# A pre-norm attention and mixture-of-experts layer: gate logits direct, base in fp32r, x loaded a period sooner, and a new order at both ends

**Trace summary.** One profiled execution on the slowest core, in us unless ns is written; L12 is line 12 of the kernel. 1 busy time (PEld: TensorE's weight loads), 2 busy tenths in 40 slices (PEclk: granted clock), 3 DMA queues, 4 the chain that ended last, 5 costly groups with the idle time before them and its releaser, 6 DMA issues.

```text
span 480.6 us, 18434 instructions
## 1 busy us (share of the span) xinstructions
PE 428.7 (89%) x7731; PEld 303.0 (63%) x7731; DVE 312.8 (65%) x877; ACT 251.6 (52%) x401; POOL 173.8 (36%) x174
## 2 busy tenths in 40 slices
PE   7468896989999899999999999989999998999696
PEld 2223553566766667676757667676767675767486
DVE  5757585756767477857867676856785577547423
ACT  2122332647466663657376655667465736673541
POOL 3730762522434362524344263436253234301000
PEclk9877999899999999999999999999999999999979
DMA  6995110275005610363007500471027300000000
GB/s 205 290 270 158 39 19 3 63 184 113 4 24 156 180 25 3 96 195 89 5 25 204 151 3 27 123 211 26 3 79 191 89 5 24 4 4 1 23 0 23
DMA packets 53617, 40.10 MB, mean 83 GB/s; under 512 B 19573, under 2 KB 51848, under 8 KB 51976
## 3 DMA queue, kind: packets, MB, share of 16 engines
q1 hardware_dynamic: 52648, 38.22, 29.4%
q10 hardware_dynamic: 896, 0.79, 0.5%
HBM read 21.30 MB, written 17.30 MB: 80 GB/s over the span
## 4 chain that ended last, share of the span: by engine, by line
PE 61%; DVE 18%; DMA 7%; ACT 6%; issue 4%; SPq 1%; POOL 1%; ACTq 1%; DVEq 0%; POOLq 0%
PE down L1210 13%; PE up L1198 10%; PE att L1127 6%; DVE neg_max L797 6%; PE score L1109 4%; DVE rsum L835 4%; PE max L1068 3%; PE max L1075 3%; PE score L1103 3%; DMA k_stack<-k_scratch 3%; DMA q_stack<-maxT 2%; PE down L1185 2%; PE att L1149 2%; DVE xn L761 2%; DMA xs<-L_attn_x 2%
## 5 line engine op out<-in xcount | busy, mean ns | idle before, releaser
L601 ACT ACTIVATE probs<-score 128x512 f32<-128x512 f32 (+1 forms) x160 | 83.2, 551 | 76.8 <-PE score L1109 74.0
L797 DVE TENSOR_REDUCE neg_max<-max 128x4 f32<-128x1024 f32 (+3 forms) x86 | 89.4, 1039 | 40.1 <-PE max L1075 40.1
L510 POOL TENSOR_TENSOR p_sum<-p_sum,probs 128x256 f32<-128x256 f32 (+1 forms) x90 | 86.4, 960 | 76.4 <-ACT probs L601 68.5
L1210 PE MATMUL down<-w_sb,hidden 128*128 128x128 f32 x720 | 93.2, 283 | 3.0 <-ACT hidden L615 3.0
L1210 PEld LDWEIGHTS down<-w_sb,hidden 128*128 128x128 f32 x720 | 85.4, 194 | 9.9 <-ACT hidden L615 6.7
L902 DVE SCALAR_TENSOR_TENSOR acc<-down,combine,acc 128x128 f32<-128x128 f32 x180 | 50.6, 344 | 49.3 <-PE down L1210 49.3
L615 ACT ACTIVATE hidden<-up,b_col 128x512 f32<-128x512 f32 x87 | 57.1, 686 | 46.7 <-PE up L1198 46.3
L1127 PE MATMUL att<-probs,v_diag 128*32 128x256 f32 (+7 forms) x1024 | 56.6, 308 | 4.1 <-ACT probs L601 2.6
L510 POOL TENSOR_TENSOR p_sum<-probs 128x896 f32<-128x896 f32 x15 | 31.5, 2099 | 65.9 <-ACT probs L601 65.9
L1127 PEld LDWEIGHTS att<-probs,v_diag 128*32 128x32 f32 x1024 | 37.0, 143 | 23.9 <-issue 14.3
L1109 PE MATMUL score<-q_stack,k_stack 51*32 51x160 bf16 (+7 forms) x2048 | 50.1, 222 | 0.0
(11 more groups left out here) (151 smaller groups left out, 612.1 us busy)
## 6 DMA issues: line engine op xcount, KB each, us to landing
q_stack<-q_scratch SPq DMA_DIRECT2D x7, 896.0 KB, 6.3
k_stack<-k_scratch SPq DMA_DIRECT2D x7, 896.0 KB, 5.8
q_scratch<-q_parts SPq DMA_DIRECT2D x16, 192.0 KB, 2.9
k_scratch<-k_parts SPq DMA_DIRECT2D x16, 192.0 KB, 3.2
xs<-L_attn_x SPq DMA_DIRECT2D x8, 256.0 KB, 3.1
k_scratch<-k_parts SPq DMA_DIRECT2D x16, 128.0 KB, 2.6
v_scratch<-v_tok SPq DMA_DIRECT2D x8, 256.0 KB, 3.5
v_diag<-v_scratch SPq DMA_DIRECT2D x32, 64.0 KB, 2.2
```

The source lines that it names most:

```text
L510: pool.tensor_tensor(total, sofar, new, ALU.add).then_inc(key_sums, 1)
L601: nc.scalar.activation(probs_of(u, 1)[:, 0, :], score_ps[n % 2][:, 0:UNIT_COLS[u]], ACT.Exp, scale=SCALE).then_inc(exps, 1)
L797: nc.vector.tensor_reduce(neg_max[:, b * NQ + qt, :].rearrange("p (f m) -> p f m", f=2)[:, :, hp:hp + n], ps[:, :, 0:n * keys].rearrange(" ...
L1210: last = mm(banks[e % len(banks)][:, t * C:t * C + C], hidden[:, (e * CH + c) % HIDS, t * P:t * P + P], w2_sb[:, e * CH + c, :], start=(c ...
```

**Timings so far.**

| | us |
|---|---|
| median of 3 runs (lowest, highest) | 484.16 (481.14, 486.72) |
| profiled execution: its time, its span | 482.75, 480.6 |
| busy: TensorE, its weight loads, VectorE, ScalarE, GpSimd | 428.7, 303.0, 312.8, 251.6, 173.8 |
| TensorE busy in 100 to 400 us, at granted clock 1.00 | 282.0 of 300 |
| TensorE busy in 0 to 40 us (clock 0.98 in 0 to 20, 0.67 in 20 to 40) | 25.5 of 40 |
| TensorE busy in 440 to 481 us (clock 0.91) | 32.7 of 41 |
| gate matmuls of pair 0 and of pair 6 begin at | 84.88 and 402.42 |
| gate matmuls of pair 7 begin at | 449.15 |

**Task.**

```python
x = x + attention(layernorm(x))        # rotary q, k; causal softmax; projection
# with xn = layernorm(x):
gate_logits = xn @ Wg + bg                         # [tokens, 6]
topk_w, topk_idx = jax.lax.top_k(gate_logits, 2)
combine = sum(one_hot(topk_idx, 6) * softmax(topk_w)[..., None], axis=-2)
h = gelu(xn @ W1[e] + b1[e])                       # erf gelu, for each expert e
y = h @ W2[e] + b2[e]
out = x + sum over e of combine[:, e] * y
```

**Patch.**

- The gate's logits come token by token: x_h and x_l are the weights, and the high and low parts of Wg stand side by side as 16 moving columns. Before, 8 rows of 512 columns were computed, copied with the bias by ScalarE and transposed. The bias is now added on VectorE, with the sum of the halves.
- The base (combine @ b2) is one fp32r matmul per 128 tokens over 70 rows: high parts at 0 and 32, low parts at 64. b2 is loaded three times. VectorE splits combine with two more operations.
- x is loaded three pairs ahead, not two; x_keep is loaded by DMA and not copied by ScalarE.
- Opening: GpSimd's first fill of v_diag waits for xn of pair 1; the splits of W1 and Wg stand behind the first maxima; the constant products (`warm`) are fewer and stand elsewhere; both stacks of pair 1 are loaded behind the shift that carries pair 0's first rows of maxima (before, one ahead and one behind); period 1's first maxima are done in the opening.
- In a period: up 10 stands ahead of the projection; front_v ahead of maxima 2 on VectorE.
- In the last period the down projection of expert 5 stands behind the transposes of x2.
- End: six ups and a down before the gate's result is needed; the down projections use two banks of their own, which the gate does not touch; e^gap is computed on GpSimd by a power; the last down, its weighing and the store go in two halves.

```diff
@@ sync
+            load_again(0)
             front(1)
             values(0, 0)
-            stack(1, 1, which=(0,))
+            sp.wait_ge(base_zero, 2)
+            for n in range(3):
+                sp.dma_start(b2_rows[KB * n:KB * n + E, :], b2).then_inc(loaded_b2, 16)
             shift(0, 0, 0)
-            stack(1, 1, which=(1,))
+            stack(1, 1)
             load_x(2)
+            load_again(1)
             shift(0, 0, 1)
             values(1, 1)
+            load_x(3)
...
@@ gpsimd
             front_third(0)
+            pool.wait_ge(xn_ready, 2)
             zeros(0)
...
+            pool.wait_ge(gate_step, GATE_STEPS * (PAIRS - 1) + 5)
+            pool.tensor_tensor(gap_p[:, :], euler[:, :], gap[:, :], ALU.pow).then_inc(gap_exp, 1)
@@ scalar
-                if prev:
-                    gate_rows(f)
                 first_sums(p, 0)
...
-                if more:
-                    keep_x(p + 1)
...
-            gate_rows(f)
-            gate_exp(f)
             for n in range(NCH):
                 gelu(f, n, banks=last_up)
-                if n == CH - 1:
+                if n == 5:
                     weight_rows(f)
@@ vector
-                nc.vector.tensor_copy(logits[:, :, :], up_ps[1][:, :].rearrange("p (t e) -> p t e", t=TT)[:, :, 0:8]).then_inc(gate_step, 1)
+                both = up_ps[1][:, 0:16 * TT].rearrange("p (t n e) -> p t n e", t=TT, n=2)
+                nc.vector.tensor_tensor(logits_h[:, :, :], both[:, :, 0, :], bg_all[:, None, :].to_broadcast([P, TT, 8]), ALU.add).then_inc(gate_step, 1)
                 dve.wait_ge(gate_step, step + 1)
+                nc.vector.tensor_tensor(logits[:, :, :], both[:, :, 1, :], logits_h[:, :, :], ALU.add).then_inc(gate_step, 1)
...
+                high = combine_hl[:, :, 0:2 * KB].rearrange("p t (n k) -> p t n k", n=2)[:, :, :, 0:E]
+                nc.vector.tensor_copy(high, combine[:, :, None, :].to_broadcast([P, TT, 2, E])).then_inc(comb_high, 1)
+                dve.wait_ge(comb_high, p + 1)
+                nc.vector.tensor_tensor(combine_hl[:, :, 2 * KB:BASE], combine[:, :, :], combine_hl[:, :, 0:E].bitcast(F32),
+                                        ALU.subtract).then_inc(comb_ready, 1)
...
-            dve.wait_ge(w_split, 2)
-            nc.vector.tensor_tensor(wg_l[:, :], wg_f[:, :], wg_h[:, :].bitcast(F32), ALU.subtract).then_inc(w_split, 1)
-            nc.vector.tensor_tensor(w1_l[:, :, :], w1_f[:, :, :], w1_h[:, :, :].bitcast(F32), ALU.subtract).then_inc(w_split, 1)
             maxima(0, 0, 0, NMAX, banks=first_max)
             max_cut(0, 0)
-            maxima(0, 1, 0, NMAX, banks=two_max)
+            maxima(0, 1, 0, 4, banks=two_max)
+            dve.wait_ge(w_split, 2)
+            nc.vector.tensor_tensor(w1_l[:, :, :], w1_f[:, :, :], w1_h[:, :, :].bitcast(F32), ALU.subtract).then_inc(w_split, 1)
+            maxima(0, 1, 4, NMAX, banks=two_max)
...
@@ tensor
-            def gate_rows(p):
+            def gate_logits(p):
                 pe.wait_ge(xl_ready, p + 1)
                 reuse(pe, gelus, NCH * p)
-                for n, (ww, xx) in enumerate(((wg_h, x_h), (wg_h, x_l), (wg_l, x_h))):
-                    last = mm(up_ps[1][0:8, :], ww[:, :], xx[:, :], start=(n == 0), stop=(n == 2))
-                last.then_inc(logitsT_ps, 1)
-
-            def gate_columns(p):
-                pe.wait_ge(logitsT_ready, p + 1)
                 for t in range(TT):
-                    last = nc.tensor.transpose(up_ps[1][:, t * P:t * P + P], logitsT[:, t * P:t * P + P], ident)
+                    for n, xx in enumerate((x_h, x_l)):
+                        last = mm(up_ps[1][:, 16 * t:16 * t + 16], xx[:, t * P:t * P + P], wg_hl[:, :, :].rearrange("p n e -> p (n e)"),
+                                  start=(n == 0), stop=(n == 1))
                 last.then_inc(logits_ps, 1)
...
                 if more:
                     max_rows(p + 1, 0)
+                if prev:
+                    up(f, 10)
                 project(p)
                 if prev:
                     lower(f, 4)
-                    up(f, 10)
                     up(f, 11)
...
-                if prev:
+                if more:
                     lower(f, 5)
                 transpose_x2(p)
+                if not more:
+                    lower(f, 5)
...
-            warm(10)
-            maxima(0, 0, 0, 0, NMAX, banks=first_max)
             warm(6)
+            maxima(0, 0, 0, 0, 3, banks=first_max)
+            warm(4)
+            maxima(0, 0, 0, 3, 4, banks=first_max)
+            warm(3)
...
-            gate_rows(f)
+            gate_logits(f)
             pe.wait_ge(exps, NSP * PAIRS)
             pe.wait_ge(max_done, NMP * PAIRS)
-            up(f, 0, banks=last_up)
-            up(f, 1, banks=last_up)
-            gate_columns(f)
-            up(f, 2, banks=last_up)
-            up(f, 3, banks=last_up)
+            pe.wait_ge(maxT_ready, 2 * PAIRS)
+            for n in range(6):
+                up(f, n, banks=last_up)
+            lower(f, 0, banks=last_down)
             weight_rows(f)
-            up(f, 4, banks=last_up)
+            up(f, 6, banks=last_up)
+            up(f, 7, banks=last_up)
+            lower(f, 1, banks=last_down)
             base(f)
...
```

More of the change, by code:

```diff
@@ L233, in layer_program @@
         last_up = [up_ps[0], *score_ps, max_ps[:, 0, :]]
-        last_down = [down, att]
+        last_down = [att, max_ps[:, 1, :]]
         q_dram = [nc.dram_tensor(f"q_scratch{n}", [2, HALF, HS, TOK], BF16).ap() for n in range(2)]
@@ L307, in layer_program @@
         gap_exp = sem("gap_exp")
+        comb_whole = sem("comb_whole")
+        comb_high = sem("comb_high")
         comb_ready = sem("comb_ready")
+        b2_split = sem("b2_split")
         combT_ps = sem("combT_ps")
@@ L316, in layer_program @@
         weighted = sem("weighted")
+        y_half = sem("y_half")
+        out_half = sem("out_half")
         stored = sem("stored")
-        GATE_STEPS = 9
+        GATE_STEPS = 10
         NSP, NVP, NMP, NKP = 2 * NSU, 2 * NVU, 2 * NMAX, 2 * NKS
-        NC_DMA, NWA_DMA, NW_DMA = 1, 2, 8
+        NC_DMA, NWA_DMA, NW_DMA = 1, 2, 7
         STACK_DMA = 16 * 2
@@ L439, in step @@
                     shift(p + 1, 1 - buf, 0)
+                    load_again(p + 1)
+                if loads:
+                    load_x(p + 3)
                 if prev:
@@ L447, in _ @@
             stack(0, 0, slice(T, TOK), done=late_in)
+            load_again(0)
             front(1)
             values(0, 0)
-            stack(1, 1, which=(0,))
+            sp.wait_ge(base_zero, 2)
+            for n in range(3):
+                sp.dma_start(b2_rows[KB * n:KB * n + E, :], b2).then_inc(loaded_b2, 16)
             shift(0, 0, 0)
-            stack(1, 1, which=(1,))
+            stack(1, 1)
             load_x(2)
+            load_again(1)
             shift(0, 0, 1)
             values(1, 1)
+            load_x(3)
             shift(1, 1, 0)
             for p in range(1, PAIRS):
-                step(p, p % 2, p + 2 < PAIRS, p + 1 < PAIRS, prev=p > 0)
-            store(PAIRS - 1)
-            sp.wait_ge(stored, 16 * PAIRS)
+                step(p, p % 2, p + 3 < PAIRS, p + 1 < PAIRS, prev=p > 0)
+            for hf in range(2):
+                half = slice(TT // 2 * hf, TT // 2 * hf + TT // 2)
+                sp.wait_ge(out_half, hf + 1)
+                sp.dma_start(pair_of(out_pairs, PAIRS - 1)[:, half, :], acc[:, half, :]).then_inc(stored, 16)
+            sp.wait_ge(stored, 16 * PAIRS + 16)
         @block.gpsimd
@@ L629, in weight_rows @@
                 act.wait_ge(combT_ps, p + 1)
-                nc.scalar.activation(combT[:, :], down[0:E, :], ACT.Copy).then_inc(combT_ready, 1)
+                nc.scalar.activation(combT[:, :], down[0:BASE, :], ACT.Copy).then_inc(combT_ready, 1)
             def first_half(p):
@@ L904, in weigh, with step @@
                 last.then_inc(weighted, 1)
-            def step(p, loads, more, prev=True):
+            def step(p, loads, more, prev=True, ahead=False):
                 f = p - 1
-                maxima(p, 1, 0, 1)
+                if not ahead:
+                    maxima(p, 1, 0, 1)
                 if prev:
                     gate_top(f)
-                maxima(p, 1, 1, 2)
+                if not ahead:
+                    maxima(p, 1, 1, 2)
                 if prev:
@@ L916, in step @@
                     front_qk(p + 1, 1)
-                maxima(p, 1, 2, 3)
                 if more:
                     front_v(p + 1)
+                maxima(p, 1, 2, 3)
                 if prev:
@@ L983, in _ @@
             front_v(1)
-            dve.wait_ge(w_split, 2)
-            nc.vector.tensor_tensor(wg_l[:, :], wg_f[:, :], wg_h[:, :].bitcast(F32), ALU.subtract).then_inc(w_split, 1)
-            nc.vector.tensor_tensor(w1_l[:, :, :], w1_f[:, :, :], w1_h[:, :, :].bitcast(F32), ALU.subtract).then_inc(w_split, 1)
             maxima(0, 0, 0, NMAX, banks=first_max)
             max_cut(0, 0)
```

(73 more changed lines are left out.)

118 lines of the change are left out of this document (58 added, 60 removed).

**Forecast.** TensorE was taken to bound the kernel over its middle, busy about 94% of the time between 100 and 400 us. 484.2 less 12 (middle), 6 (opening) and 7 (end) gave 459 us, range 451 to 469.

**After the run.** Faster: a run takes 3.6% less time than it did.

| | before | after |
|---|---|---|
| median, us | 484.04 (481.14 to 486.72, 4 runs) | 468.56 (463.02 to 473.52, 4 runs) |
| ratio of the times, 95% interval | | 0.9635 (0.9534 to 0.9737) |
| profiled execution: time, span | 482.75, 480.6 | 473.52, 471.7 |
| busy: TensorE, VectorE, ScalarE, GpSimd | 428.7, 312.8, 251.6, 173.8 | 426.4, 321.5, 239.3, 175.1 |

The ratio compares the faster executions alone (463.02 and 466.21 us of the changed kernel), since the other two lie over 1.5% above the fastest. The profiled execution of the changed kernel was the slowest of its four; its span is 8.9 us shorter, the medians differ by 15.5.

What follows compares the result with a forecast made beforehand.

Steps and rivals of the forecast that it cites:

- gate and base cost 2.66 us, will cost 1.2, so 1.9 us a pair: Middle: narrow gate matmuls and fp32r base relieve TensorE; with two waits removed, 1.9 us a pair, 12 us over seven.
- The wait at yT: Middle: one up projection put where TensorE waits for yT, counted within the 1.9 us a pair.
- the opening gives 6 us: Opening: xn 4.4 us shorter once GpSimd's fill waits, W1's 1.75 us split behind the first maxima; 6 us taken.
- the other side: Whole kernel: full weight loads, combine waiting for VectorE, low clock in the opening; 490 us, slower by over 1% at 0.02.
- fewer constant products in the chain: Opening: fewer constant products stand on the chain behind the first maxima; part of the 6 us, no size of its own.
- the end gives 7 us: End: TensorE's gap of about 4 us closes, base shrinks, a down projection leaves the path, half the last store goes; 7 us.
- the table load: End: ScalarE's table load of 1.28 us between gate and gelus goes, helping close TensorE's gap of about 4 us.
- the down projection in front of the gate's result: End: a down projection placed before the gate's result helps close TensorE's gap of about 4 us.
- the lowered clock: End: the base, 2.00 us at a lowered clock, shrinks; part of the 7 us.
- the last down projection of the previous pair leaves the path, 2 us: Last period: the previous pair's last down projection leaves the path to x_l, about 2 us of the end's 7.

**Why the prediction held, and where its steps did not.**

The prediction was 459 us, as 12 us off the middle, 6 off the opening and 7 off the end. The time fell from 484.0 to 468.6 us, by 15.5 where 25 were forecast. That is inside the range of 451 to 469, but only by 0.4 us: the opening came out with the wrong sign, the end's part was half of the forecast once the last period is counted with it, and that the number held all the same is partly luck. On another occasion the changed kernel's median was 470.5 us, outside the range, against 486.8 for the kernel before.

**The main cause of what was gained is the middle, where the change takes work and waits off TensorE together**: from the gate of pair 0 to that of pair 6 the trace went from 317.9 to 309.1 us, by 8.8 us; the end gained 6.5, and the opening and the last period lost 3.5 and 2.9. The parts need one another. With the direct gate and the fp32r base alone, a period in the middle stayed at 52.3 us, though TensorE was busy 0.76 us less in each; the time went into a 0.6 us wait for VectorE's v and into waits for the k stack. With v's sum moved ahead of one group of maxima, and up projection 10 moved to where TensorE waited for yT, it fell to 51.3 us. The full change has 51.0. These periods were all at full clock, so their gain is no effect of the clock.

**The step "gate and base cost 2.66 us, will cost 1.2, so 1.9 us a pair" was mis-sized.** The durations were not far off (the base went from 1.12 to 0.41 us, gate matmuls and transposes from 1.54 to between 0.8 and 1.1). But TensorE's busy time fell by 0.76 us a period with gate and base alone, and by 1.06 with the whole change, where 1.46 were forecast, and its chain in a loop is closed by other engines. The last four of the six periods became 1.3 us shorter each, and that only with the two moves. The wait at yT did go, as forecast, and a wait of 0.7 us for a gelu came one projection later.

**The step "the opening gives 6 us" failed: it became 3.5 us longer.** Its first half came true. xn fell from 5.55 to 2.43 us, 3.1 us where 4.4 were forecast, and the first maxima began at 27.8 us instead of 34.3. Two things were overlooked.

- x_keep now comes by a DMA issued behind the big stacks, and lands 8.3 us later. GpSimd waits for it, and the third parts of q and k, which SyncE must send before the rows of the first maxima, wait behind GpSimd. So the rows went out at 42.4 us, 0.3 later than before, and the lead of 6.4 us was gone. With those two operations alone put ahead of the sum that needs x_keep, the rows went out at 38.0 us, the gate of pair 0 began at 83.0 us instead of 88.1 and 89.6 in the two traces of the change, and the median fell from 470.5 to 465.6 us (the intervals of the two ratios overlap; the trace shows the mechanism).
- From the sending of the rows to the gate of pair 0, the trace took 45.7 us instead of 42.4, at a mean granted clock of 0.83 instead of 0.96. That is the rest of the loss, together with the two groups of maxima that moved into the opening. The prediction named the low clock only among the reasons of the other side. It is not peculiar to the new order of the opening: with that order left as before, and only the gate and the base changed, the same stretch took 46.2 us at 0.85. With TensorE's idle time filled by useless matmuls it took 44.0 us at 0.88. What lowers the clock there was not found.

The prediction also counted on fewer constant products in the chain; in all they became 89 from 84.

**The step "the end gives 7 us" came out at 6.5, for other reasons in large part.** The forecast named the table load, the down projection in front of the gate's result, and the lowered clock. The direct gate and the base alone brought the end from 31.4 to 26.8 us, with the table load not on the chain; TensorE was busy 3.9 us less there, mostly since its clock no longer fell (mean 0.99 against 0.88). That the direct gate is what kept the clock up is likely, as none of the seven traces with it has the fall in that place, and was not shown by itself. The new order, banks and halved store bring the end from 27.2 to 24.9, 2.3 us; 1.0 of these comes from the halved weighing and store.

**The step "the last down projection of the previous pair leaves the path, 2 us", which the forecast counted in the 7 us of the end, failed.** In the last period TensorE now waits 2.0 us for xn ahead of the transposes of x2, and does the projection behind them. The last period took 46.7 us before and 46.4 where the new program ran at a mean clock of 0.96; in the change's own two traces it took 49.6, with a stretch at half clock of some 10 us. Last period and end together gave 3.6 us in those traces, and 6.8 in the one with the higher clock.

The strongest way to the other side (full weight loads for narrow matmuls, VectorE's added operations, a low clock in the opening: 490 us) was not met, though two of its mechanisms exist: combine's split delays the transposes (once by 1.85 us), and the clock is lower in the opening. The full weight loads are not paid: a load of the gate's weights lasts 0.19 us, and yet a gate matmul starts every 0.11 us.

What stays open: why the clock falls where it does, above all in the opening and in the last period of most traces and not of one with the same instructions there; the last 0.3 us a period of the middle; and what the run of 463.0 us, which left no trace, had that the profiled one of 473.5 had not. That it kept its clock in the last period is likely, and not shown: its mean granted clock was 0.98, against 0.95.

**What to carry to other kernels.**

Taking work from the busiest engine in a software-pipelined loop gains only when the next thing it waits for moves as well: list its waits in one period, and move the producers along with the cut. When a copy is replaced by a DMA, ask which queue it stands in, behind how many bytes, and what stands behind its consumer in that engine's order: an 8.3 us landing behind the stacks undid a lead of 6.4 us. Cut a trace at one recurring instruction and compare stretch by stretch, with the granted clock beside each; totals hid a loss of 3.5 us and one of 2.9, and most of both went with a lower clock. One mark more inside a stretch (here the sending of the rows) tells a wait from a low clock.

**What the runs showed of the hardware.**

- A small operation of VectorE can take the length of the GpSimd operation beside it. The cast of combine to fp32r, 128x48, took 0.19 us at its shortest and 1.83 at its longest, started 0.03 us after a sum of GpSimd that lasted 1.82 us. In the two traces of the change and in that of gate and base alone, it ran beside such a sum in 19 of 24 pairs, and each time ended 0.04 us after it. In the opening the cast of 128x32 maxima took 1.70 us, from 34.22 to 35.92, beside a fill that GpSimd ran from 34.08 to 35.89; alone it took 0.18. The Trainium skill, "SBUF — State Buffer", section "Who interferes with whom", states that the two engines share a pair of ports as an exclusive lock, which casts and tensor_scalar can take, and that the later one fully blocks; by that rule, the ends at 35.92 and 35.89 agree.
- TensorE's granted clock fell to its lower level, 1.2 of 2.4 GHz, in places that can differ between kernels with the same instructions there. The last period of the change was granted 0.86 in one trace and 0.96 in another whose only edit lay 350 us earlier; the difference is 3.2 us.
- A gate of eight matmuls of 16 columns with 128x128 weights in fp32r took one start every 0.11 us at full clock (0.21 at half), while the base of four matmuls of 128 columns took 0.41 us. Each weight load's record lasts 0.19 us at full clock, so the loads overlap; they too start 0.11 us apart.
